# A two-layer graph attention kernel on one core: binning operations moved from VectorE to ScalarE and TensorE, and the opening, the passage from scores to sums and the end reordered by groups

### What is the reference?

```python
def _L0_gnn_ref(h, w, a, src, dst):
    hi = h[src]
    hj = h[dst]
    hij = jnp.concatenate([hi, hj], axis=-1)
    e = jnp.matmul(jax.nn.leaky_relu(jnp.matmul(hij, w), LEAKY_ALPHA), a)
    exp_e = jnp.exp(e)
    denom = jax.ops.segment_sum(exp_e, src, num_segments=N)
    att = exp_e / denom[src]
    return jax.ops.segment_sum(hi * att, dst, num_segments=N)

def _L1_gnn_ref(x, edge_index, W, A_left, A_right, residual_projection):
    H = jnp.matmul(x, W).reshape(n, HEADS, OUT_DIM).transpose(1, 0, 2)
    H_s = jnp.einsum('hnd,hd->hn', H, A_left[..., 0])
    H_t = jnp.einsum('hnd,hd->hn', H, A_right[..., 0])
    s = H_s[:, src] + H_t[:, tgt]
    s = jnp.where(s >= 0, s, ALPHA * s)
    s = jnp.exp(s - jnp.max(s))
    denom = jnp.zeros((HEADS, n), dtype=s.dtype).at[:, src].add(s)
    alpha = s / (denom[:, src] + EPS)
    agg = jnp.zeros((HEADS, n, OUT_DIM), dtype=H.dtype).at[:, src].add(alpha[..., None] * H[:, tgt])
    agg = agg + jnp.matmul(x, residual_projection).reshape(n, HEADS, OUT_DIM).transpose(1, 0, 2)
    return jax.nn.elu(agg.transpose(1, 0, 2).reshape(n, HEADS * OUT_DIM))

x = _layernorm(x + _L0_gnn_ref(x, L0_gnn_w, L0_gnn_a, src, dst), axis=-1)
x = _layernorm(x + _L1_gnn_ref(x, edge_index, L1_gnn_W, L1_gnn_A_left, L1_gnn_A_right, L1_gnn_residual_projection), axis=-1)
```

### What does the change do?

In the binning, VectorE's sums over `base_ps` go (TensorE adds all 36 column blocks into one of 49 columns, ScalarE copies it out), the low part of the product is made by a matmul with the negated high part and a copy on ScalarE, the store into `k.SL` moves to ScalarE, the lane one-hots of 8 of 36 columns are made on ScalarE (absolute distance, then Relu), and three quarters of the comparison of keys with keys are made instead of all. The rank sums run over 7 columns instead of 4. The opening loads `dst` first and no longer waits for `X` before the binning; it looks at every 64th edge instead of every 16th, and the keys of the first two windows are made apart from those of the other five of their chunk. The count of placed edges moves into `score_edges`, the split of X into the first steps of `layer0_sums`, and in `elu_and_norm` the last five of 13 groups are added up on VectorE instead of TensorE.

```diff
-STEP = 16
+STEP = 64
...
+                load(0, slice(0, FIRST), first_read)
+                load(0, slice(FIRST, CHUNK), read[0])
+                load(1, slice(0, CHUNK), read[1])
...
-                    nc.vector.tensor_tensor(same[:, n % 2, 0:W_T * W_T].rearrange("p (a b) -> p a b", b=W_T), key_b,
-                                            k.key[:, n, :].unsqueeze(1).to_broadcast([P, W_T, W_T]),
-                                            ALU.is_equal).then_inc(s["same"], 1)
+                    eq, key = same[:, n % 2, :], k.key[:, n, :]
+                    nc.vector.tensor_tensor(eq[:, 0:HALF * W_T].rearrange("p (t c) -> p t c", c=W_T)[:, :, HALF:W_T], key_b[:, 0:HALF, :],
+                                            key[:, HALF:W_T].unsqueeze(1).to_broadcast([P, HALF, HALF]), ALU.is_equal)
+                    by_half = [P, 2, HALF, HALF]
+                    nc.vector.tensor_tensor(
+                        eq.rearrange("p (h x) -> p h x", h=2)[:, :, 0:HALF * W_T].rearrange("p h (t c) -> p h t c", c=W_T)[:, :, :, 0:HALF],
+                        key_b.rearrange("p (h t) c -> p h t c", h=2),
+                        key.rearrange("p (h c) -> p h c", h=2).unsqueeze(2).to_broadcast(by_half),
+                        ALU.is_equal).then_inc(s["same"], 1)
 
...
-                    by = [P, W_T, P // LANE_G, LANE_G]
+                    by = [P, EARLY, P // LANE_G, LANE_G]
                     nc.vector.tensor_tensor(
-                        lanes[:].rearrange("p t (u v) -> p t u v", v=LANE_G),
+                        lanes[:, 0:EARLY].rearrange("p t (u v) -> p t u v", v=LANE_G),
                         k.iota_b[:].rearrange("p (u v) -> p u v", v=LANE_G).unsqueeze(1).to_broadcast(by),
-                        rank_b[:].unsqueeze(2).to_broadcast(by), ALU.is_equal).then_inc(s["lanes"], 1)
+                        rank_b[:, 0:EARLY].unsqueeze(2).to_broadcast(by), ALU.is_equal).then_inc(s["lanes"], 1)
...
-                def keep(n):
-                    dve.wait_ge(s["raw"], n + 1)
-                    nc.vector.tensor_scalar(k.SL[:, :, n, 0:NB], raw[:, n % 2, :].rearrange("p (a b) -> p a b", a=2), -1.0, None,
-                                            ALU.add).then_inc(s["kept"], 1)
-
-                def low(n):
-                    dve.wait_ge(s["high"], n + 1)
-                    nc.vector.tensor_tensor(PQ[:, n, 1, :], prod[:, n % 2, 0:2 * C], PQ[:, n, 0, :], ALU.subtract
-                                            ).then_inc(s["low"], 1)
-
-                nc.vector.memset(k.SL[:], -1.0)
-                place_keys(0)
+                nc.vector.memset(minus_one[:], -1.0)
+                nc.vector.tensor_scalar(negated[:], k.ident[:], -1.0, None, ALU.mult).then_inc(s["const"], 1)
...
+                    if n == -2:
+                        place_keys(0, slice(FIRST, CHUNK), read[0], CHUNK - FIRST)
...
-                        sum_base(n + 2)
...
-                    for t in range(0, W_T, SUB_T):
-                        ins = nc.tensor.matmul(base_ps, k.above_b[:], oh[:, n % RING, t:t + SUB_T, :], start=(t == 0),
-                                               stop=(t == W_T - SUB_T))
+                    for t in range(W_T):
+                        ins = nc.tensor.matmul(base_ps, k.above_b[:], oh[:, n % RING, t, :], start=(t == 0), stop=(t == W_T - 1))
...
-                    nc.tensor.matmul(prod[:, n % 2, 0:2 * C], xt[:, n % 2, :], k.w0, start=True, stop=True
...
+                def take_off(n):
+                    if n == 0:
+                        pe.wait_ge(s["const"], 1)
+                    pe.wait_ge(s["high"], n + 1)
+                    nc.tensor.matmul(prod[:, n % 2, 0:2 * C], negated[:], PQ[:, n, 0, :], start=False, stop=True, skip_group_check=True
+                                     ).then_inc(s["rest"], 1)
...
-                    nc.scalar.copy(key_b, k.key[:, n, :].unsqueeze(2).to_broadcast([P, W_T, W_T])).then_inc(s["key_spread"], 1)
+                    nc.scalar.copy(key_b, k.key[:, n, :].unsqueeze(2).to_broadcast([P, W_T, HALF])).then_inc(s["key_spread"], 1)
...
+                def take_base(n):
+                    if n >= 1:
+                        act.wait_ge(s["picked"], n)
+                    act.wait_ge(s["base"], n + 1)
+                    nc.scalar.copy(base_sum[:], base_ps).then_inc(s["base_summed"], 1)
+
+                def measure_ranks(n):
+                    if n >= 1:
+                        act.wait_ge(s["late_lanes"], n)
+                    for t in range(LATE):
+                        ins = nc.scalar.activation(far[:, t, :], k.iota_b[:], ACT.Abs, scale=-1.0,
+                                                   bias=rank_sum[:, n % 2, EARLY + t:EARLY + t + 1])
+                    ins.then_inc(s["away"], 1)
+
+                def place_late(n):
+                    act.wait_ge(s["away"], n + 1)
+                    if n >= 1:
+                        act.wait_ge(s["slots"], n)
+                    nc.scalar.activation(lanes[:, EARLY:W_T], far[:], ACT.Relu, scale=-1.0, bias=k.one_col[:]).then_inc(s["late_lanes"], 1)
...
-                    nc.scalar.copy(rank_b[:], rank_sum[:].unsqueeze(2).to_broadcast([P, W_T, LANE_G])).then_inc(s["rank_spread"], 1)
+                    nc.scalar.copy(rank_b[:, 0:EARLY], rank_sum[:, n % 2, 0:EARLY].unsqueeze(2).to_broadcast([P, EARLY, LANE_G])
+                                   ).then_inc(s["rank_spread"], 1)
...
+                    nc.scalar.activation(k.SL[:, :, n, 0:NB], slots_ps.rearrange("p (a b) -> p a b", a=2), ACT.Identity, bias=minus_one[:])
...
+                def take_low(n):
+                    act.wait_ge(s["rest"], n + 1)
+                    nc.scalar.copy(PQ[:, n, 1, :], prod[:, n % 2, 0:2 * C]).then_inc(s["low"], 1)
...
-                nc.vector.memset(e0[:], 0.0)
...
+                def find_edges(h):
+                    if h >= 1:
+                        dve.wait_ge(s["counted"], h)
+                    ch.link(nc.vector.tensor_scalar(has_edge(h), k.SLs[:, halves[h], 0:NB], 0.0, None, ALU.is_ge))
+
+                def count_edges(h):
+                    nc.vector.tensor_reduce(count[:, h:h + 1], has_edge(h).rearrange("p a b -> p (a b)"), AX.X, ALU.add
+                                            ).then_inc(s["counted"], 1)
+
+                def compare_count():
+                    dve.wait_ge(s["count_summed"], 1)
+                    nc.vector.tensor_scalar(flag[:], cps, float(edges), None, ALU.is_equal).then_inc(s["flagged"], 1)
...
-def scaled_parts(nc, k, X, den, xs, parts):
...
-                for c in range(NB // GX):
-                    nc.vector.tensor_tensor(xs[:, chunk(c), :], X[:, chunk(c), :],
-                                            rden[:, chunk(c)].unsqueeze(2).to_broadcast([P, GX, C]), ALU.mult).then_inc(s["scaled"], 1)
-                for c in range(NB // GX):
-                    dve.wait_ge(s["high"], c + 1)
-                    nc.vector.tensor_tensor(xs[:, chunk(c), :], xs[:, chunk(c), :], parts[:, chunk(c), 0, :], ALU.subtract
-                                            ).then_inc(s["rest"], 1)
-                for c in range(NB // GX):
-                    dve.wait_ge(s["middle"], c + 1)
-                    nc.vector.tensor_tensor(parts[:, chunk(c), 2, :], xs[:, chunk(c), :], parts[:, chunk(c), 1, :], ALU.subtract)
...
+    BY_SCALAR = (2, 4, 6)
...
+                def scale(c):
+                    nc.vector.tensor_tensor(xs[:, chunk(c), :], X[:, chunk(c), :],
+                                            rden[:, chunk(c)].unsqueeze(2).to_broadcast([P, GX, C]), ALU.mult).then_inc(s["scaled"], 1)
+
+                def part_rest(c):
+                    wait_scaled(dve, c)
+                    dve.wait_ge(s["part_high"], c + 1)
+                    nc.vector.tensor_tensor(xs[:, chunk(c), :], xs[:, chunk(c), :], parts[:, chunk(c), 0, :], ALU.subtract
+                                            ).then_inc(s["part_rest"], 1)
+
+                def part_low(c):
+                    dve.wait_ge(s["part_middle"], c + 1)
+                    nc.vector.tensor_tensor(parts[:, chunk(c), 2, :], xs[:, chunk(c), :], parts[:, chunk(c), 1, :], ALU.subtract
+                                            ).then_inc(s["part_low"], 1)
...
+                scale(0)
+                scale(1)
+                part_rest(0)
                 for t in range(-2, R):
+                    c = t + 3
+                    if c + 1 < PER and c + 1 not in BY_SCALAR:
+                        scale(c + 1)
+                    if c < PER:
+                        part_rest(c)
+                    if c - 1 < PER:
+                        part_low(c - 1)
...
+                    if n == 0:
+                        pe.wait_ge(s["part_low"], g + 1)
...
+                act.wait_ge(s["chain"], 2)
+                part_high(0)
+                scale(2)
+                part_high(1)
+                part_middle(0)
+                part_high(2)
+                part_middle(1)
                 widen(0)
```

(176 more changed lines are left out.)

208 lines of the change are left out of this document (109 added, 99 removed).

### Where does the old version spend its time?

How to read it: one execution, slowest core, us unless ns; L and a number is a source line. 1 busy time by engine, 2 the same in 40 slices (tenths; PEclk the granted TensorE clock), 3 DMA queues, 4 the chain that set the end, 5 groups by cost and what they waited for, 6 DMA issues and landing times. The chain is left out here.

```text
span 3475.8 us, 98797 instructions
## 1 busy us (share of the span) xinstructions
PE 3103.2 (89%) x39169; PEld 2829.8 (81%) x39169; DVE 3169.7 (91%) x5154; ACT 2560.6 (74%) x6191; POOL 154.8 (4%) x251
## 2 busy tenths in 40 slices
PE   2667659999999999789999999987999999999996
PEld 1666657777777777589999999987999999999994
DVE  4999987999999999989999999987999999999996
ACT  1343338777777777589999999986777777777776
POOL 0000000000000000000000000000111111111110
PEclk9888889999999999889999999998999999999998
DMA  2000002222222222134333333324444444454541
GB/s 55 13 10 11 9 19 93 82 90 91 82 87 87 88 88 87 33 94 97 97 97 97 96 97 97 97 58 139 156 158 158 156 158 152 158 158 156 159 130 38
DMA packets 173154, 332.88 MB, mean 96 GB/s; under 512 B 54849, under 2 KB 108693, under 8 KB 172690
## 3 DMA queue, kind: packets, MB, share of 16 engines
q1 hardware_dynamic: 172690, 326.50, 30.9%
HBM read 320.77 MB, written 5.66 MB: 94 GB/s over the span
## 5 line engine op out<-in xcount | busy, mean ns | idle before, releaser
L902 PE MATMUL l_gathered<-xp,l_src_onehot 128*128 128x128 bf16 x7203 | 463.2, 220 | 28.7 <-DVE l_src_onehot L829 28.7
L621 PE MATMUL sc_z<-sc_onehot,pq 128*128 128x256 f32 (+1 forms) x2450 | 427.7, 297 | 43.8 <-DVE sc_leaky L564 42.6
L1249 PE MATMUL l_gathered<-hp,l_onehot 128*128 128x128 bf16 x7203 | 458.9, 219 | 0.0
L902 PEld LDWEIGHTS l_gathered<-xp,l_src_onehot 128*128 128x128 bf16 x7203 | 404.7, 98 | 43.1 <-DVE l_src_onehot L829 28.7
L704 ACT ACTIVATE sc_leaky<-sc_z 128x1024 f32<-128x1024 f32 (+3 forms) x325 | 310.2, 954 | 154.1 <-PE sc_z L625 95.3
L748 DVE TENSOR_TENSOR l_lane<-iota_b,l_lane_pairs 128x896 bf16<-128x896 bf16 x686 | 422.5, 616 | 0.0
L1263 PE MATMUL l_acc<-e,l_lane_wide 128*128 128x132 f32 x2744 | 399.3, 286 | 16.4 <-ACT e L1318 16.4
L564 DVE SCALAR_TENSOR_TENSOR sc_leaky<-sc_z,sc_leaky 128x1024 f32<-128x1024 f32 (+3 forms) x325 | 370.3, 1139 | 47.3 <-ACT sc_leaky L704 44.0
L1249 PEld LDWEIGHTS l_gathered<-hp,l_onehot 128*128 128x128 bf16 x7203 | 406.5, 98 | 0.4
L625 PE MATMUL sc_z<-sc_onehot,pq 128*128 128x256 f32 (+1 forms) x2450 | 402.6, 287 | 0.0
L621 PEld LDWEIGHTS sc_z<-sc_onehot,pq 128*128 128x128 f32 x2450 | 341.9, 195 | 58.6 <-issue 57.0
(11 more groups left out here) (223 smaller groups left out, 5993.6 us busy)
## 6 DMA issues: line engine op xcount, KB each, us to landing
l_got<-edge_rows_wide SPq DMA_DIRECT2D x343, 448.0 KB, 3.8
l_got<-edge_rows_src SPq DMA_DIRECT2D x343, 224.0 KB, 3.2
placed<-edge_rows SPq DMA_DIRECT2D x144, 512.0 KB, 3.7
out_dram<-X SPq DMA_DIRECT2D x12, 256.0 KB
edge_rows<-bin_bytes SPq DMA_DIRECT2D x98, 6.1 KB
edge_rows_wide<-bin_rows SPq DMA_DIRECT2D x98, 12.2 KB
placed<-edge_rows SPq DMA_DIRECT2D x24, 64.0 KB, 2.8
placed<-edge_rows SPq DMA_DIRECT2D x6, 256.0 KB, 3.5
```

Of the source, the lines that this page charges most:

```text
L621: nc.tensor.matmul(z[:, b, 0:nw, :], PQ[:, b0 + b, q, 0:C], hot[:, r % HOTS, b, 0, 0:nw, :], start=(b == u and q == 0), stop=False)
L902: ins = nc.tensor.matmul(gps[:, t % 2, i * P:(i + 1) * P], hot[:, t % RING, i, :], parts[:, g * GX + i, q, :], start=(q == 0), stop=(q == 2))
L1249: ins = nc.tensor.matmul(gps[:, t % 2, i * P:(i + 1) * P], dst_hot[:, t % RING, i, :], hp[:, g * GX + i, q, 0:C], start=(q == 0), stop=(q ...
```

### How long did it take before?

| | us |
|---|---|
| median of 3 runs | 3478.37 |
| lowest and highest run | 3476.63, 3479.76 |
| profiled execution, its own time | 3477.63 |
| its span | 3475.8 |
| PE busy (89%), PEld busy (81%) | 3103.2, 2829.8 |
| DVE busy (91%) | 3169.7 |
| ACT busy (74%) | 2560.6 |
| POOL busy (4%) | 154.8 |

### Did it help?

The edit saved 3.1% of the run time.

The kernel after the change takes 3370.88 us (median of 4 runs, 3369.39 to 3371.61) against 3479.02 us before (4 runs, 3476.63 to 3479.76): a ratio of 0.969, 95% interval 0.9673 to 0.9707, so 108 us less. The profiled execution took 3371.61 us, its span is 3369.8 us, 106.0 us less than the 3475.8 us of before.

The account below looks back on a forecast made before the run. The prediction took VectorE to bound the binning and summed savings of 48 us (windows), 27 (opening), 9 (passage), 2 (memset) and 4 (end) to 90 us, giving 3388 us, 8 times in 10 between 3360 and 3424 us.

Parts of the forecast that it names:

- The engine that bounds: In the binning, VectorE was taken as the limit, busy 98.75 of 100 us, with PE at 66.90 and ACT at 38.81.
- The length of a window: In the binning, each of 49 windows was to go from 9.17 to 8.2 us, saving 48 us.
- The handover: In the binning, engines waiting on each other were to lengthen a window from VectorE's 7.6 us to 8.2 us.
- The work taken off VectorE: Per binning window: 0.57 us of lane comparison, 0.42 subtraction, 0.31 sum over PSUM, about 0.2 net from smaller pieces.
- ScalarE near its limit: In the binning, ScalarE's work was to roughly double, to about 7 us a window, making it one of three nearly full engines.
- The 36 matmuls of `base`: In the binning, `base` as 36 matmuls was to add about 1 us a window on PE, bringing it to some 7.2 us.
- The opening: Before the binning, `dst` first, shorter counts and no wait for X were to save 27 us, 2 of them from the early start.
- The passage to layer 0: From denominators to first gather, 34 us were to become about 10; longer first steps (12 us) and counting (3) left 9 net.
- Counting the placed edges within the scores: In the scores, the moved counting was to add about 3 us, charged against the passage's saving.
- Taking the memset of 2.1 us off the scores' opening: At the start of the scores, removing this memset was to save 2 us.
- The end: At the end of the kernel, the change was to save about 4 us.
- The forecast way to the slower side: In the binning, ScalarE's longer order and new handoffs chain into an 11 us window, 3526 us in all; chance of slower 0.05.

### Why the time fell, and where the prediction was right and wrong

The main cause of the 108 us is that VectorE, which is busy nearly all through the binning, was given less to do in each of its 49 windows. With the old binning loop alone put back, the kernel took 3438.35 us instead of 3370.88, 67 us more, and a window 8.92 us instead of 7.53. (A window's length is read between the starts of its lane comparison, the VectorE instruction that makes the lane one-hots.)

**The engine that bounds: right.** The prediction said that VectorE bounds the binning. It is at 98.75 of 100 us before and at 99.50 after. With ScalarE making the lane one-hots of only 4 columns and VectorE four more, ScalarE fell from 89 to 66 us of 100 and the kernel took 3387.14 us, 16 us more.

**The length of a window: the step that failed.** The prediction put VectorE's own need at about 7.6 us and then took 8.2 us, because "three engines nearly full in fixed orders wait on each other". The runs show no such surcharge: the window takes 7.53 us, and VectorE waits 0.5 us in the 100 us from 200 to 300. Taking the differences of the rows instead (2549 - 2015 ns for the lanes, 418 for the low part, 308 for the sum, 183 for the store, 25 for the key comparison, less 107 ns for the wider rank sums) gives 1.36 us a window; measured are 1.35. The rows of the smaller pieces, before and then after (0 to 700 us):

```profile
L249 DVE TENSOR_TENSOR bin_same<-e,placed 128x1296 bf16<-128x1296 bf16 x49 | 40.5, 827 | 0.0
...
L272 DVE TENSOR_REDUCE bin_rank_sum<-bin_rank_ps 128x36 f32<-128x144 f32 x49 | 14.8, 302 | 4.0 <-PE bin_rank_ps L358 3.6
...
L292 DVE TENSOR_SCALAR SL<-bin_raw 128x98 bf16<-128x98 bf16 x49 | 9.0, 183 | 3.6 <-ACT bin_raw L427 3.6
```

```profile
L219 DVE TENSOR_TENSOR bin_same<-e,placed 128x648 bf16<-128x648 bf16 x49 | 23.8, 485 | 0.0
...
L216 DVE TENSOR_TENSOR bin_same<-e,placed 128x324 bf16<-128x324 bf16 x49 | 15.5, 317 | 0.0
```

That the two agree so closely is in part luck. Over the whole stretch from the first to the last lane comparison, before and then after,

```profile
75.80:501.70 425.90, 288.01 (x3669) 266.39 (x3667) 416.91 (x517) 162.22 (x465) 0.00 (x0) 0.87 0.06 10
```

```profile
47.20:408.50 361.30, 268.54 (x4437) 231.57 (x4437) 356.75 (x420) 320.36 (x1039) 0.00 (x0) 0.92 0.07 12
```

VectorE's busy time fell from 416.91 to 356.75 us, 1.25 us a window, and its idle time from 9.0 to 4.6 us, 0.09 us a window. Of the moves only the lane one-hots were varied by themselves; the prices of the others are these differences.

Three sizes were off. The handover was put at 0.6 us a window in the sum, and VectorE's waiting did not grow at all. The reason is read from the loop and was not tested by itself: one-hots are asked for two windows ahead and rank sums one, so a result is mostly there when its turn comes. And the window before was put at 9.17 us, by dividing the stage's whole length, with its run-in and run-out, by 49; from the first to the last lane comparison it is 8.87 us. The work taken off VectorE was put at 1.5 us a window, a little more than the 1.36 us of the rows. The errors partly cancelled: 48 us were forecast, 64.6 came.

**ScalarE near its limit: right as a warning, wrong as a cost.** It is at 89 of 100 us, and the room is real but small. With 12 columns on it instead of 8, ScalarE stood at 99.95, VectorE at 88, and the kernel took 3399.45 us with windows of 8.17 us. Of the three splits tried, 8 columns is the shortest, and the window follows whichever engine is full.

**The 36 matmuls of `base`: mis-sized, with no effect.** They were put at 1 us more a window; they cost 62.4 us in all, against 63.2 for the 12 wider ones. TensorE rose from 66.90 to 75.01 of 100 us because the windows are shorter: it is 5.9 us a window before (0.669 x 8.87) and 5.6 us after, where 7.2 were forecast. The fall goes with the granted clock, 0.86 before and 0.93 after: the 1764 matmuls that fill the slots are the same in both kernels, and they cost 117.5 us before and 101.2 after, 0.33 us a window less.

**The opening: right.** 27 us forecast, 28.6 measured to the first lane comparison. The first keys come even 33.8 us earlier (26.86 against 60.70 us), but the second window's one-hots stand behind the keys of the other five windows of their chunk, whose edges come only at 36.9 us, since SyncE issues one window's loads every 2 us.

**The passage to layer 0: mis-sized.** The first gather (the matmuls that fetch the rows of X for a step of layer 0's sums) was expected about 10 us after the denominators, and it comes after 10.2 instead of 34.0. But the first seven steps then give back not 12 us but 21.4, so that 2.4 are left. The forecast counted VectorE's work in those steps, and not the order: in five places VectorE waits for ScalarE's copy of a chunk, 10.3 us in all, and the step's own one-hots and messages stand behind that wait. With all chunks split in bulk ahead of the first gather, the stretch from the denominators to the eighth gather took 41.75 us instead of 48.91 (51.31 before the change), and the median was 3364.82 us. So about 7 of the 21.4 us are waiting, and the other 14, an estimate by that difference, are near the forecast 12. Here the handover does cost: the copy is made and used in one and the same step. Ahead of three of the five copies ScalarE was still scaling a chunk itself (2.15 us each), and 7.3 of the 10.3 us of waiting are there; how much would stay without these scalings was not tested.

**Smaller terms.** Counting the placed edges within the scores was put at 3 us and costs 0.4. Taking the memset of 2.1 us off the scores' opening was put at 2 us and brought none: VectorE now waits 3.40 us there for the first rows to land instead of 0.49. The end was put at 4 us and brought 9.7: with the old last stage put back, the stage was 6.5 us longer, in one run, while 3.0 us are a wait that the kernel before had in code that both share and that did not come back. These 3.0 us and the 1.1 us between the layers belong to no line of the change.

The sum: 27 + 48 + 9 + 2 + 4 = 90 us forecast, 28.6 + 64.6 + 2.0 + (-0.1) + 9.7 + 1.1 = 106 us measured. The -0.1 us is the passage from the binning to the scores, where the memset was forecast to give 2. The total came 16 us above the forecast because the loop and the end brought 22 us more than was put down for them and the passage 7 us less; the other terms nearly cancel. The forecast way to the slower side, a window of 11 us through ScalarE's longer order, did not occur; even with 12 columns on ScalarE, which filled it, the window was only 8.17 us.

### What carries over to other kernels?

Where one engine is at 98 of 100 us and the loop lets the others work a round or more ahead of it, count the work moved off it by differences of rows, without a surcharge for the handovers, until another engine gets full (here 1.36 us a window by the rows, 1.35 measured); and read the period from the first and the last start of an instruction that comes once in each round, not from the stage's length. Before weaving work into another stage's steps, look whether a step waits for something that it asks of the other engine itself: here such round trips, some with further work of that engine ahead of them, made the woven order 7 us slower than doing it all ahead. That asking one step earlier would cure it was not tried. Look for the split of work at which two engines are about equally full, and expect both sides of it to be steep (here 16 us for 4 columns too few and 29 us for 4 too many).

### What did the runs show of the hardware?

Two casts on VectorE lasted as long as a memset on GpSimd beside them. GpSimd now fills `k.SL` in the opening:

```profile
1.33 4.35 POOL L1950 MEMSET SL<- 128x5100 bf16 x1
1.43 4.33 DVE L1959 CAST iota<-iota_i 128x128 f32<-128x128 int32 x1 [0.18 <-POOL part_i L1949]
...
1.57 4.26 DVE L1960 CAST iota_b<-iota_i 128x128 bf16<-128x128 int32 x1
```

The same two casts took 0.23 and 0.22 us in the kernel before, with nothing on GpSimd beside them. The Trainium skill, "SBUF — State Buffer", section "Who interferes with whom", says that VectorE and GpSimd share a pair of ports as an exclusive lock, that casts and copies can use it, and that whoever comes second is blocked until the other is through. This trace agrees: the memset ends at 5.68 us and the casts at 5.76 and 5.83 us. The second cast stands behind the first in VectorE's order, so it need not have been held itself. It costs nothing here, as VectorE then waits until 11.73 us for `dst`; no run moved the memset within the opening.

The wait "issue" of 3.15 us ahead of one VectorE instruction at the start of the last stage was in the one trace taken of the kernel before and in none of the six others, of which one has the same instructions in that stage. What makes it was not tried.
